# Attention of layers 2 and 4: values in one visit, output tiles inside later turns, one result bank and three turned-score banks

**Profile.** How to read it: one execution, slowest core, us unless ns; L and a number is a source line. 1 busy time by engine, 2 the same in 40 slices (tenths; PEclk the granted TensorE clock), 3 DMA queues, 4 the chain that set the end, 5 groups by cost and what they waited for, 6 DMA issues and landing times. The chain is left out here.

```text
span 2442.8 us, 26808 instructions
## 1 busy us (share of the span) xinstructions
PE 1715.7 (70%) x8658; PEld 948.3 (39%) x8658; DVE 1445.0 (59%) x2738; ACT 990.2 (41%) x1961; POOL 317.5 (13%) x481
## 2 busy tenths in 40 slices
PE   1457244786999999638703597886599757798697
PEld 1344122333444444424303443554366423344355
DVE  3643888545666664873385323555899666552554
ACT  1353266441555556213451023552222333472364
POOL 2000200011222222000053001000000021230200
PEclk9779555796999999868856899998699877897899
DMA  2150100243222210010000100001000143410001
GB/s 46 48 139 21 45 0 0 104 154 96 67 66 62 72 55 2 0 39 0 0 0 0 62 0 11 1 1 36 0 1 1 47 126 81 70 19 22 13 0 34
DMA packets 90719, 94.27 MB, mean 39 GB/s; under 512 B 13466, under 2 KB 85404, under 8 KB 90052
## 3 DMA queue, kind: packets, MB, share of 16 engines
q1 hardware_dynamic: 88834, 89.25, 12.9%
q0 software_dynamic: 768, 2.10, 0.5%
q10 hardware_dynamic: 1010, 1.57, 0.3%
HBM read 67.56 MB, written 25.32 MB: 38 GB/s over the span
## 5 line engine op out<-in xcount | busy, mean ns | idle before, releaser
L1286 DVE TENSOR_REDUCE l1a_top<-l1a_s_ps 128x2 f32<-128x768 f32 (+3 forms) x256 | 204.2, 821 | 128.4 <-PE l1a_s_ps L1109 112.7
L1234 ACT ACTIVATE l1a_pt<-l1a_st_ps 128x384 f32<-128x384 f32 (+1 forms) x384 | 194.0, 525 | 205.5 <-PE l1a_st_ps L1131 205.5
L1148 PE MATMUL l1a_o_ps<-l1a_pt,l_v 128*33 128x512 f32 (+3 forms) x1024 | 175.1, 442 | 12.6 <-DVE l1a_o L1312 12.6
L1086 POOL TENSOR_SCALAR_AFFINE_SELECT l1a_pt<-l1a_pt 128x256 f32<-128x256 f32 x256 | 103.9, 407 | 322.9 <-ACT l1a_pt L1234 322.9
L1286 DVE TENSOR_REDUCE l3a_top<-l3a_s_ps 128x2 f32<-128x768 f32 (+3 forms) x128 | 100.3, 821 | 75.7 <-PE l3a_s_ps L1109 66.8
L1131 PE MATMUL l1a_st_ps<-l1a_qs,l1a_ks 98*128 98x512 bf16 (+3 forms) x512 | 128.7, 306 | 14.9 <-DMA l1a_qs<-l_m 12.7
L1234 ACT ACTIVATE l3a_pt<-l3a_st_ps 128x384 f32<-128x384 f32 (+1 forms) x192 | 94.4, 524 | 107.0 <-PE l3a_st_ps L1131 104.7
L1104 PE MATMUL l1a_s_ps<-l1a_ks,l1a_qs 96*128 96x384 bf16 (+3 forms) x512 | 109.7, 319 | 17.7 <-DMA l1a_qs<-q 15.6
L2557 PE MATMUL f_y_ps<-f_w_down,f_pool_a 128*128 128x256 f32 x96 | 24.4, 419 | 114.5 <-DVE f_pool_a L2464 114.5
L2028 DVE CUSTOM_DVE_ANT_0 l2a_probs<-l2a_s_ps,bias_table 128x512 f32<-128x512 f32 (+3 forms) x128 | 56.1, 487 | 74.7 <-PE l2a_s_ps L1899 74.6
L1985 ACT ACTIVATE l2a_probs<-l2a_probs,l2a_top 128x512 f32<-128x512 f32 (+3 forms) x128 | 70.7, 553 | 68.2 <-DVE l2a_top L2028 68.2
(11 more groups left out here) (463 smaller groups left out, 4009.2 us busy)
## 6 DMA issues: line engine op xcount, KB each, us to landing
l1a_ks<-k SPq DMA_DIRECT2D x192, 64.0 KB, 2.3
l1a_qs<-q SPq DMA_DIRECT2D x192, 64.0 KB, 2.3
l0a_qs<-q SPq DMA_DIRECT2D x48, 128.0 KB, 3.1
q<-l1p_parts SPq DMA_DIRECT2D x16, 384.0 KB
k<-l1p_parts SPq DMA_DIRECT2D x16, 384.0 KB, 2.6
l3a_ks<-k SPq DMA_DIRECT2D x96, 64.0 KB
l3a_qs<-q SPq DMA_DIRECT2D x96, 64.0 KB
q<-l0p_parts SPq DMA_DIRECT2D x8, 384.0 KB, 2.6
```

Of the source, the lines that this page charges most:

```text
L1086: pool.affine_select(out=tiles, in_=tiles, compare_op=ALU.is_ge, fill=0.0, base=0, pattern=[[0, 2], [1, P]], channel_multiplier=-1).then_i ...
L1148: ins = pe.matmul(o_ps[n * STRIP:n * STRIP + E, c % 2, kb * P:SEQ], v_all[:, b * TPB + kb, head, :], pt[:, p % NB, n % 2, OFF[kb]:OFF[kb] ...
L1234: act.activation(pt[:, p % NB, i % 2, lo:hi], st_ps[:, n % 2, 0:hi - lo], ACT.Exp).then_inc(exped, 1)
L1286: ins = dve.tensor_reduce(col[:, :, qb], s_ps[:, slot:slot + 2, lo:hi], AX.X, ALU.max, negate=True)
```

**Old kernel.**

| what | before |
|---|---|
| time, median of 3 runs | 2433.26 us (2432.25 to 2440.35) |
| the profiled execution: time, span | 2444.47 us, 2442.8 us |
| granted clock of TensorE, mean | 0.846 of full speed |
| PE, DVE, ACT, POOL busy over the span | 1715.7, 1445.0, 990.2, 317.5 us |
| layer 2's attention: turns; output part | 590 to 985 us; 985 to 1054 us |
| layer 4's attention: turns; output part | 2040 to 2218 us; 2218 to 2254 us |
| a DVE pass over the heads of one sequence, 128x2048 f32 | 2.29 us |

**Task.**

```
# layer 2: two score maps of 16 wide for each of 16 heads, values 32 wide
s1, s2 = q1 @ k1.T * 0.25, q2 @ k2.T * 0.25           # causal mask on both
o = (softmax(s1) - lam * softmax(s2)) @ v             # one head: [512, 32]
lam = exp(sum(lq1 * lk1)) - exp(sum(lq2 * lk2)) + lambda_init
o = layernorm(o, over the 32 of the head) * (1 - lambda_init)
h = h + concat(o) @ Wc                                # [512, 512] @ [512, 256]

# layer 4: one score map of 16 wide for each of 16 heads, values 16 wide
o = softmax(q @ k.T * 0.25 + causal) @ v
h = h + concat(o) @ Wo + bo                           # [512, 256] @ [256, 256]
```

**Modification.**

`attend_turned` becomes `attend_flow`, and `attend`, which nothing called, is removed.

- Layer 2 has no mask matmuls: VectorE adds a causal table (0 or a large negative number) to the scores of each tile and takes the maximum in the same operation, one for each unit and tile instead of one for both units. Layer 4 keeps mask matmuls and plain reductions.
- The products of a pair with the values (layer 4: of two pairs) stand in one place of a turn, and write one result bank; the turned scores have three banks instead of two. The probabilities have three buffers in both layers (layer 4 had four).
- Normalising and the output products of a sequence stand in the turns of the next one. Four heads at a time are centred by VectorE and squared by ScalarE. One tile is turned per turn and multiplied in the next one, in the banks of the scores, which all users take in a fixed order of slots.
- Layer 4's output bias is added to `h` by GpSimd at the start, no longer by a matmul in each product.
- In `attend_rows` (layer 3) the turn of the sums and its copy stand behind the first score steps of the next turn instead of at the end of the turn.

```diff
-    NB = CL + 2 if CL == 1 else 4
+    NB = 3
+    table_mask = maps == 2
+    TILES = ((2, 0, 384),), ((1, 0, 256), (0, 256, 384)), ((3, 0, 512),)
+    CHUNK = 4
...
-        st_ps = s.ps("st_ps", [P, 2, SEQ])
-        o_ps = s.ps("o_ps", [P, 2, SEQ])
+        st_ps = s.ps("st_ps", [P, 3, SEQ])
+        o_ps = s.ps("o_ps", [P, SEQ])
...
+        chunk_at, scale_at, output_at = {}, {}, {}
+        for b in range(BATCH):
+            first = last_finish(b) + (4 if maps == 2 else 1)
+            if maps == 2:
+                for k in range(CPB):
+                    chunk_at[CB * b + CHUNK * (k + 1) + 1] = (b, k)
+                scale_at[last_finish(b) + 2] = b
+            for q in range(TPB):
+                output_at[first + q] = b * TPB + q
...
 # GpSimd
+                if has_bo:
+                    pool.wait_ge(ready, 16 * len(loads))
+                    for i in range(NT):
+                        pool.tensor_tensor(h[:, i, :], h[:, i, :], bo[:], ALU.add).then_inc(h_ready, 1)
...
 # TensorE: the order of a turn
                 for t in range(TURNS):
                     p = t - LEAD
-                    places = weighed_at(p - 1)
+                    if 0 <= p < NP:
+                        turned_scores(p, 0)
                     if t < NP:
                         score(t, 0)
                     if 0 <= p < NP:
-                        turned_scores(p, 0)
                         turned_scores(p, 1)
-                    for c, kb in places[0]:
-                        weigh(c, kb)
                     if t < NP:
                         score(t, 1)
                     if t >= GP and t % GP == 0 and t // GP <= NG:
                         turn_maxima(t)
                     if 0 <= p < NP:
                         turned_scores(p, 2)
-                    if backed_at(p - 1) is not None:
-                        turn_back(backed_at(p - 1))
-                    for c, kb in places[1]:
-                        weigh(c, kb)
+                    if weighed_at(p) is not None:
+                        weigh(weighed_at(p))
                     if 0 <= p < NP:
                         turned_scores(p, 3)
                     if t < NP:
                         score(t, 2)
                     if 0 <= p < NP:
                         turned_scores(p, 4)
-                    for c, kb in places[2]:
-                        weigh(c, kb)
-                    if 0 <= p < NP:
                         turned_scores(p, 5)
...
+                    if p in output_at:
+                        turn_output(output_at[p])
+                    if p - 1 in output_at:
+                        product(output_at[p - 1])
+                    if weighed_at(p) is not None:
+                        turn_back(weighed_at(p))
...
 # VectorE: a maximum, and the order of a turn
                     for qb, lo, hi in TILES[step]:
+                        if table_mask:
+                            for u in range(2):
+                                ins = dve.tensor_tensor_reduce(
+                                    out=trash[:, slot // 2, u, lo:hi], in0=s_ps[:, slot + u, lo:hi],
+                                    in1=causal[:, SEQ - (hi - lo):SEQ], scale=-1.0, scalar=3e38, op0=ALU.add,
+                                    op1=ALU.min, accum_out=col[:, u, qb:qb + 1])
+                        else:
+                            ins = dve.tensor_reduce(col[:, :, qb], s_ps[:, slot:slot + 2, lo:hi], AX.X, ALU.max,
+                                                    negate=True)
...
+                for t in range(TURNS + 1):
                     p = t - LEAD
+                    if finished_at(p) is not None:
+                        finish(finished_at(p))
+                    if p - 2 in output_at:
+                        add_output(output_at[p - 2])
...
+                    if p - 2 in chunk_at:
+                        variance(*chunk_at[p - 2])
                     if t < NP:
                         maximum(t, 2)
-                    if backed_at(p - 1) is not None:
-                        finish(backed_at(p - 1))
...
+                    if p in chunk_at:
+                        centre_first(*chunk_at[p])
+                    if maps == 2 and p - 1 in scale_at:
+                        reciprocal_root(scale_at[p - 1])
+                    if maps == 2 and p + 1 in output_at:
+                        scale(output_at[p + 1])
...
 # attend_rows, TensorE (ScalarE's copy moves in the same way)
                         if t < NP:
                             score(t, 2 * j)
                             score(t, 2 * j + 1)
+                        if j == 0 and 0 <= t - 2 < NP:
+                            turn_sums(t - 2)
...
-                    if 0 <= t - 1 < NP:
-                        turn_sums(t - 1)
```

More of the change, by code:

```diff
@@ L971, in attend_turned @@
         inv = s.sb("inv", [P, CU, TPB])
-        o = s.sb("o", [P, BATCH * heads, TPB, dv])
-        both = s.sb("both", [P, 2, TPB, dv])
-        o_now = s.sb("o_now", [P, TPB, heads * dv])
+        o = s.sb("o", [P, 2, TPB, HD])
         ot = s.sb("ot", [P, 2, HD])
@@ L1029, in attend_turned, with weighed_at, finished_at, last_finish @@
         PER_GROUP = 2 * 6 * maps * (2 if a.get("split_heads") else 1)
-        def weighed_at(turn):
-            if CL == 1:
-                return ([(turn, 0)], [(turn, 1)], [(turn, 2), (turn, 3)]) if 0 <= turn < NC else ([], [], [])
-            c = (turn - 1) // 2
-            if not 0 <= c < NC:
-                return [], [], []
-            return ([(c, 0)], [(c, 1)], []) if turn % 2 == 1 else ([], [(c, 2)], [(c, 3)])
-        def backed_at(turn):
-            if CL == 1:
-                return turn - 1 if 0 <= turn - 1 < NC else None
-            c = (turn - 3) // 2
-            return c if turn % 2 == 1 and 0 <= c < NC else None
-        TURNS = NP + LEAD + 1 + (2 if CL == 2 else 1)
+        def weighed_at(p):
+            c = p // CL - 1
+            return c if p % CL == 0 and 0 <= c < NC else None
+        def finished_at(p):
+            return weighed_at(p - 1)
+        def last_finish(b):
+            return CL * (CB * b + CB) + 1
+        chunk_at, scale_at, output_at = {}, {}, {}
[7 more added lines that the diff above has]
+                output_at[first + q] = b * TPB + q
+        TURNS = max(output_at) + 2 + LEAD
+        slots, slot_no = [], {}
+        for t in range(TURNS):
+            p = t - LEAD
+            steps = [("score", t, step) for step in range(3)] if t < NP else [("maxima",)] if t == NP else []
+            steps += [("turn", output_at[p])] if p in output_at else []
+            steps += [("product", output_at[p - 1])] if p - 1 in output_at else []
+            for item in steps:
+                slot_no[item] = len(slots)
+                slots.append(item)
+        def maxima_slot(t):
+            return slot_no[("score", t, 1) if t < NP else ("maxima",)] % 2 * 2
         with nc.Block() as block:
@@ L1090, in _, with take_slot @@
             def _(pe):
+                def take_slot(item):
+                    n = slot_no[item]
+                    if n >= 2:
+                        before = slots[n - 2]
+                        if before[0] == "score":
+                            pe.wait_ge(maxed, 3 * before[1] + before[2] + 1)
+                            if before[2] == 1 and before[1] >= GP and before[1] % GP == 0:
+                                pe.wait_ge(m_mid, before[1] // GP)
+                        elif before[0] == "maxima":
+                            pe.wait_ge(m_mid, NG)
+                        elif before[0] == "turn":
+                            pe.wait_ge(o_copied, before[1] + 1)
+                        else:
+                            pe.wait_ge(y_added, before[1] + 1)
+                    return n % 2 * 2
@@ L1091, in score @@
                 def score(t, step):
[L1092 to L1093 removed]
+                    g, pl = t // GP, t % GP
                     if step == 0 and pl == 0:
                         pe.wait_ge(stack_in[g % RING], 16 * PER_GROUP * (g // RING + 1))
[L1096 to L1099 removed]
@@ L1100, in score @@
-                    tiles = ((2, 0, 384),), ((1, 0, 256), (0, 256, 384)), ((3, 0, 512),)
+                    slot = take_slot(("score", t, step))
                     for u in range(2):
                         at = g % RING, 2 * pl + u
-                        for k, (qb, lo, hi) in enumerate(tiles[step]):
-                            pe.matmul(s_ps[:, slot + u, lo:hi], qs[0:ROWS, at[0], at[1], qb * P:(qb + 1) * P],
-                                      ks[0:ROWS, at[0], at[1], 0:hi - lo], start=(k == 0), stop=False,
-                                      skip_group_check=True)
@@ L1107, in score @@
-                    for u in range(2):
-                        lo, hi = ((256, 384), (128, 384), (384, 512))[step]
-                        ins = pe.matmul(s_ps[:, slot + u, lo:hi].rearrange("p (a q) -> p a q", q=P), ident_bf[:],
```

(64 more changed lines are left out.)

639 lines of the change are left out of this document (128 added, 511 removed).

**Predicted.** TensorE set the pace of layer 2's attention; after the change VectorE, with 386 us, would be its bound. From 2433 us, gains of 7 (layer 2), 16 (layer 4) and 1 (layer 3) gave about 2410 us, range 2378 to 2442.

**Outcome.** Run time went down by 1.5%.

The changed kernel took 2397.45 us (median of 4, 2393.66 to 2405.83) beside 2435.33 us of the kernel before: a ratio of 0.9847, interval 0.9815 to 0.9879. It is about 38 us faster; the forecast was 2410 us, 23 us faster than the time known then. The profiled execution after has a span of 2396.4 us. Measured again later, the changed kernel took 2397.69 us. Stages vary too: where the code of a stage was that of the changed kernel, single executions gave 461.9 to 463.7 us for layer 2's attention and 209.3 to 213.5 us for layer 4's.

The account below looks back on a forecast made before the run.

Parts of the forecast that it names:

- Before the change TensorE sets the pace of layer 2's turns: Layer 2's attention before the change: TensorE busy 377 of the 395 us of turns at clock 0.99, VectorE 251 us.
- TensorE is relieved by 64 us of mask matmuls: Layer 2: TensorE loses 384 mask matmuls, 63.6 us busy, and takes in 44 us of the tail: 357 us.
- VectorE pays 292 us for 512 fused operations instead of 204 for the reductions, and becomes the bound with 386 us: Layer 2: 512 fused operations at 0.570 us replace 256 reductions; with 47 us of tail work VectorE has 386 us.
- The moved work is hidden up to 12 % of waiting and 18 us: Layer 2: VectorE, 88% full, takes 439 us; about 18 us stay exposed behind the last batch.
- Layer 2 gains 7 us: Layer 2's attention: 457 us instead of 464.
- Layer 4 gains 16 us: Layer 4: 36 us tail loses bias matmuls; 10 us left behind, 10 us more in the turns: 16 us gained.
- Layer 3 gains about 1 us: Layer 3: turning the sums a turn later frees little, 0 to 3 us; the copies stay.
- One result bank and shared score slots make both engines wait (the forecast way to slower): Layer 2: VectorE only 80% full, turns 483 us, 501 us with the end; whole about 2454 us; slower had chance 0.17.

**Why the prediction was right on the whole and wrong in its steps.**

The time of 2410 us with a range of 2378 to 2442 held the measured 2397 us, and faster was forecast with a chance of 0.69. That the total came so near is luck: several terms of the sum were wrong, with different signs. The main cause of the outcome was not in the sum at all. It is the new order of TensorE's work in layer 2's turns, above all that TensorE visits the values once in a turn: plain turns went from 6.2 to 5.42 us. In a kernel with this order, with normalising and output tiles put back behind the turns, layer 2's attention took 452 us, 45 less than the 497 us of the kernel before; with the values split into three visits it took 490 us and the turn 6.0 us, so in that kernel the one visit, with the place of one copy that was moved with it, is worth 38 us. With mask matmuls, plain reductions and two turned-score banks on top of the unsplit order it took 476 us: there the whole new order is worth 22 of the 45 us, masks and third bank together 23. How much of these 22 is the one visit alone is not shown. In all, by the profiled executions: shorter turns took 46 us off layer 2 and the moved work put 12 back, layer 4 gained 32, and layer 3 lost 17.

Step by step:

- **Before the change TensorE sets the pace of layer 2's turns: right.** It was busy for 366 of 393.5 us.
- **TensorE is relieved by 64 us of mask matmuls: mis-sized.** With the masks put back alone TensorE was busy for 407 us of layer 2's attention instead of 386, 21 us more, because matmuls overlap. And layer 2 took 465.4 us instead of 463.7, a plain turn 5.44 us instead of 5.42: what TensorE is spared it waits for VectorE's division of the one result bank, 0.30 us in each plain turn, where with the masks it did not wait.
- **VectorE pays 292 us for 512 fused operations instead of 204 for the reductions, and becomes the bound with 386 us: wrong.** What failed is the price of 570 ns, the duration and the accumulator read added up. In a row such operations start 0.62, 0.48, 0.35 and 0.21 us apart for 512, 384, 256 and 128 columns, 0.41 us on average, or 212 us for all. By the same measure the 256 reductions took 188 us (1.14, 0.87, 0.60 and 0.33 us). VectorE was busy 339 us, and 317 with the reductions put back: the table costs it some 22 us, not 88. The Trainium skill, "Perfetto Trace Analysis", section on the per-instruction lifecycle, says that the profile's window of a VectorE instruction runs until its writes are acknowledged; so durations of neighbours overlap, as this trace shows (0.69 us long, 0.62 us apart). Neither engine is full in the changed kernel: its plain turn of 5.42 us is a loop from one to the other, 2.28 us of value matmuls, 0.8 us to the third score step, 1.23 us for VectorE's two maxima and 1.1 us for its division, which the next value matmuls wait for. That VectorE would wait for that score step behind the long value visit was forecast, and is so.
- **The moved work is hidden up to 12 % of waiting and 18 us: wrong.** Normalising and output tiles cost 62 us inside layer 2's turns and freed 50 us behind them; with both put back behind the turns layer 2 was 11.5 us faster. Turns with moved work take 6.95 to 8.9 us instead of 5.42. TensorE has 30 us more to do in the turns, and it waits 17 us more for VectorE's division, which stands behind the centring of four heads (1.7 us in such a turn).
- **Layer 2 gains 7 us: it gained 34.** The price of the fused operations and the order of the values that was left out are errors in the same direction; the mask matmuls and the moved work are errors against them.
- **Layer 4 gains 16 us: it gained 32.** Output tiles inside the turns gave some 7 us (220 us of attention with them behind the turns, 209.3 to 213.5 in four executions with them inside). With the tiles behind the turns, the bias on GpSimd and TensorE at clock 1.00, the 16 tiles took 27.6 us instead of the 36 us of the kernel before, where the clock was 0.71. The third bank, which the sum did not price, is the largest part: without it layer 4 took 10 us more in the changed kernel, and 18 us more where the tiles stood behind the turns.
- **Layer 3 gains about 1 us: it lost 17.** With its sums put back alone the kernel took 2379.93 us instead of 2397.45 and layer 3's attention 200 us instead of 217. The step looked only at the wait that the move takes away (19.6 to 5.9 us). It missed two that hang on the same event: TensorE waits 18.3 us for ScalarE's copy of the sums, and VectorE's first operation of a turn waits for the turned sums, 7.6 us in 13 turns. It missed the clock too. TensorE was idle for only 6 us more in layer 3, but busy for 179 us instead of 168 with the same 1024 matmuls, at a granted clock of 0.92 instead of 0.96: with these waits in the turns the clock fell to its lower level (1.2 GHz) again and again.
- **One result bank and shared score slots make both engines wait (the forecast way to slower): so, but for less.** TensorE waited 32 us in layer 2's turns for VectorE's division, against 12 us before, and 15 us with the moved work behind the turns. The bank that this frees is the third one of the turned scores: with two of those the whole took 2429 us, 32 us more.

By the two profiled executions layers 2 and 4 gained 27 and 16 us more than forecast and layer 3 lost 18 us against its forecast: 25 us too fast in all. The medians show 12.5 us of them, mostly because the profiled execution of the kernel before was itself 9 us above its median.

**What to carry to other kernels.**

Don't price a row of short operations by adding up their durations: take the distance between starts. When TensorE is full, count how often a turn changes between kinds of matmul before counting the matmuls; gathering the wide f32 ones was worth up to 0.6 us of a 6 us turn here, the removed masks almost nothing, since a wait for VectorE took their place. So look also for the loop that runs through two engines and one buffer: it bounds the turn though neither engine is full. Work moved into a full loop is not free because it has vanished from the end: measure the turns that hold it (5.42 us plain, 8.9 with output tiles), and the engine that waits behind the moved operation. And before a step is moved later, list every engine that waits on its semaphore, not only the one whose wait is to go, and expect new waits of TensorE to cost clock as well: 6 us of idle time came with 12 us of slower matmuls in layer 3.

**What the runs showed of the hardware that was not expected.**

- A fused add-and-reduce with an accumulator read costs VectorE little more than half of a plain reduction of both units: starts 0.62 us apart for 512 columns, beside 1.14 us for 1024. The accumulator read, shown as 83 ns, starts together with the next operation.
- 384 mask matmuls that the profile shows with 63.6 us of busy time made TensorE 21 us busier when put back (407 against 386 us) and layer 2's attention 1.7 us longer, with TensorE busy for 84 % of the turns' time without them (343.6 of 408.9 us).
- With two turned-score banks the three turns in which ScalarE takes a square root grew from 5.42 us to 9.7, 10.9 and 11.0 us. The root comes with two function table loads of 1.28 us each, TensorE waited 2.63 us for the exponentials behind them, and the granted clock was down after the wait (0.83 and 0.69 over two of these turns). With three banks the same loads cost nothing: the turn took 5.42 us.
- In layer 3 a placement that left TensorE 6 us more idle made the same 1024 matmuls busy for 179.4 us instead of 167.7, at a granted clock of 0.92 instead of 0.96.
